# Differential attention on one core: how and when the negated row maxima reach the operands

## The chip, the cores and the metric

One NeuronCore of one Trainium2 chip runs the whole program; the other seven are idle. The metric is device time in microseconds (us), the median over executions.

## What is computed

Two layers, each of an attention-like part and a feed-forward part, with a layer norm before and after each and a residual sum. The change touches only the first part, differential attention over 8 sequences of 1024 rows with 16 heads of depth 16. The reference, cut to it:

```python
q1, q2 = _heads(x @ Wq1, ...), _heads(x @ Wq2, ...)      # k1, k2 likewise; v has depth 2 * d
s1 = jnp.einsum('bhqd,bhkd->bhqk', q1, k1) * scale
s2 = jnp.einsum('bhqd,bhkd->bhqk', q2, k2) * scale
a1 = jax.nn.softmax(jnp.where(causal, s1, neg_inf), axis=-1)
a2 = jax.nn.softmax(jnp.where(causal, s2, neg_inf), axis=-1)
comb = a1 - lam[None, :, None, None] * a2
out = jnp.einsum('bhqk,bhkv->bhqv', comb, v)
normed = (out - mu) * jax.lax.rsqrt(var + LN_EPS)        # mu, var over the last axis of out
```

All of it is in float32. Behind it follow a ternary feed-forward part, a gated convolution and a mixture of experts, which stay as they are.

## The kernel before, in words

`attend` (L585) works through T = 64 **pairs**: two heads of one sequence (index `a`), each with two maps (`mp`, for q1/k1 and q2/k2), so four blocks of 1024 x 1024 scores, causal. `ops` holds a pair's queries and keys in one of SL = 4 slots. To keep float32 precision with bf16 matmuls, queries and keys come as three bf16 parts each, and six products of parts are stacked as 6 x 16 = 96 rows (`KR`). Three more rows, 96 to 98, hold the negated row maxima, again as three bf16 parts, on the side of the queries and ones on the side of the keys: a matmul over all 99 rows gives the score less its row's maximum, and ScalarE only has to take the exponential.

The work is a pipeline over pairs. In **turn** t (the loop over t at L796, with NST = 48 steps of one score block each) TensorE computes the scores of pair t (`scores`, L772), mixed with three other things, by tables of steps:

- `PV_AT` (L624): after which step each of the 12 products of probabilities and values (`pv`, L779) comes. An entry of 48 or more falls in the next turn: 50 and 53, for the groups 10 and 11, are the steps 2 and 5 of turn t + 1.
- `RING_AT` (L622): score blocks of pair t + 2 without the maxima, over 96 rows (`max_item`, L734), from step 23 on and into the next turn. VectorE reduces each to its row maxima (`reduce_item`, L913). At step 27 the maxima of pair t + 1 are turned (`max_rows`, L757), and VectorE negates them into `mneg` (`max_row`, L936).
- Turns of finished sums (`turn_sums`, L763), which VectorE scales (`norm`, L943).

ScalarE takes the exponential of every score block (`exp_done`, L835). GpSimd (`gpsimd`, L841) does four things in an order fixed by its loop:

```python
for n, g in enumerate(DIAG):                       # DIAG = groups 4 to 11: eight masks
    if n == 0 and t >= 2: add_up(t - 2, 1); scale(t - 2, 1)
    if n == 0 and 1 <= t <= T: add_up(t - 1, 0)
    if n == SCALE_AT and 1 <= t <= T: scale(t - 1, 0)
    if n == PARTS_AT and t + 1 < T: max_parts(t + 1)
    if t < T:                                      # mask n: wait for exp_done of group g, then
        pool.affine_select(...).then_inc(masked, 1)
```

(The `if`s are put on one line here.) `max_parts` (L845) splits the negated maxima into three bf16 parts in `mpart`, in four dependent operations (L851 to L854). `scale` (L870) normalises a head pair's half, six operations with a power (L881) among them. A product with the values of a group from 4 on waits for its mask (`masked`, L785).

The sync queue (`sync`, L689) goes, in turn t: store heads of pair t - 3; wait until the products of pair t - 1 are done; load pair t + 3 into the slot that this frees (24 transfers of 64 KB at L685 and one of values at L687); wait for `mp_ready`; place pair t + 1 (six transfers of 4 KB at L694, one per part and head, from 16 partitions of `mpart` into one partition of the slot). TensorE waits for `max_placed` ahead of a pair's first score (L798) and for `loaded` of pair t + 2 at the same place (L800).

The stages around the change run in the order of `project_attend_ffn_conv_experts` (L1347). Its engines' queues pass from the projections to `attend` and from there to the feed-forward part without a barrier. During the projections the queue has loaded pair 0 only.

Of the kernel before, what the change touches and what calls it, by code (L numbers as in the profile page):

```python
# [13 lines left out]
ALU, ACT, AX = mybir.AluOpType, mybir.ActivationFunctionType, mybir.AxisListType  # L14

P = 128
B, S, E = 8, 1024, 256
H, D = 16, 16
# [5 lines left out]
GN = GT * P  # L24
# [560 lines left out]
def attend(nc, keep, first, I, C, parts, values, heads):  # L585
# [7 lines left out]
    KR = len(PARTS6) * D  # L593
    SL = 4
    T = B * H // 2
# [27 lines left out]
               51, 51, 53, 54, 55, 55, 58, 59, 60, 61, 62, 63, 66, 66, 67, 67, 68]  # L623
    PV_AT = [9, 16, 21, 24, 30, 34, 36, 37, 40, 43, 50, 53]  # L624
    COPY_AT = [37, 54]
    SCALE_AT, PARTS_AT = 2, 3

    def ring_step(t, k):

# [13 lines left out]
    with ExitStack() as ctx:  # L643
# [14 lines left out]
        stp = [m.ps(f"st{i}") for i in range(NS)]  # L658
        op = m.ps("pv")
        loaded, max_placed, o_stored = m.sems("loaded", SL), m.sems("max_placed", SL), m.sems("o_stored", 2)  # L660
        (ones_set, ring_ready, ring_read, max_joined, mp_steps, mp_ready, st_ready, exp_done, masked, pv_done, o_copied,
         norm_steps, joined, summed, scaled, head_ready) = (m.sem(n) for n in (
             "ones_set", "ring_ready", "ring_read", "max_joined", "mp_steps", "mp_ready", "st_ready", "exp_done", "masked",
             "pv_done", "o_copied", "norm_steps", "joined", "summed", "scaled", "head_ready"))
        pd = parts.rearrange("k m (t a d) n -> t k d a m n", d=D, a=2)
        vd = values.rearrange("(t a) p n -> t p a n", a=2)
        hd = heads.rearrange("(b c) p (s h n) -> b h p c s n", c=GB, s=GT, h=H // 2)
        LOADS = 16 * (2 * len(PARTS6) * 2 + 1)
        PLACED = 16 * 6

        def store(sp, t):
            q = t % 2
# [9 lines left out]
        def load(sp, t, s, piece=0, pieces=1):  # L682
            wanted = [(n, part, mat) for n, (a, b) in enumerate(PARTS6) for side, part in ((0, a), (2, b)) for mat in range(side, side + 2)]
            for n, part, mat in wanted[piece * len(wanted) // pieces:(piece + 1) * len(wanted) // pieces]:
                sp.dma_start(ops[s][n * D:(n + 1) * D, :, mat, :], pd[t, part, :, :, mat]).then_inc(loaded[s], 16)  # L685
            if piece == pieces - 1:
                sp.dma_start(va[s].rearrange("p a t v -> p a (t v)"), vd[t]).then_inc(loaded[s], 16)  # L687

        def sync(sp):  # L689
            def place(t, s):  # L690
                sp.wait_ge(mp_ready, t + 1)
                for k in range(3):
                    for a in range(2):
                        sp.dma_start(ops[s][KR + k:KR + k + 1, a, 0:2, :], mpart[a * NM // 2:(a + 1) * NM // 2, k, :]).then_inc(max_placed[s], 16)  # L694

            later = later_weights(I, C)
            for t in range(1, 3):
                load(sp, t, t)
            sp.wait_ge(ones_set, 1)
            place(0, 0)  # L700
            for t in range(T):
                if t >= 3:
                    store(sp, t - 3)
                if t + 3 < T:
                    if t:
                        sp.wait_ge(pv_done, t * NGR)
                    load(sp, t + 3, (t + 3) % SL)
                if t == 0:
                    sp.wait_ge(ones_set, 2)
                if t + 1 < T:  # L710
                    place(t + 1, (t + 1) % SL)
                if t < SL:
                    for dst, src, sem in later[t::SL]:
                        sp.dma_start(dst, src).then_inc(sem, 16)

        def tensor(pe):
# [17 lines left out]
            def max_item(t, n):  # L734
                a, item = ITEMS[n]
                k, s = RING_NO["max", t, n], t % SL
                if k >= NB:
                    pe.wait_ge(ring_read, k - NB + 1)
                one = ring[k % NB]
                for x, (mp, i, c) in enumerate(item):  # L740
                    w, diag = min(GN, (i + 1) * P - c * GN), i // HB == c
                    of, keys = ops[s][0:KR, a, mp, i * P:(i + 1) * P], ops[s][0:KR, a, 2 + mp, c * GN:c * GN + w]
                    if not diag:
                        ins = in_tiles(one[:, 0:w], of, keys)
                        continue
                    for row in range(0, P, VC):
                        for y, (start, stop, moving) in enumerate(allowed(keys, row, w)):
                            nc.tensor.matmul(one[row:row + VC, x * w + start:x * w + stop], of[:, row:row + VC], moving, start=(x == 0 and y == 0), stop=False,  # L748
                                             tile_position=(0, row))
                if diag:  # L750
                    last = one[:, 0:len(item) * w].rearrange("p (x n) -> p x n", n=w)[:, :, w - VC:w]
                    for row in range(0, P, VC):
                        ins = nc.tensor.matmul(last[row:row + VC], C["identb"][:, row:row + VC], bcast(C["mask"][:, row:row + VC].unsqueeze(1), [P, len(item), VC]),  # L753
                                               start=False, stop=True, tile_position=(0, row))
                ins.then_inc(ring_ready, 1)
# [16 lines left out]
            def scores(t, n):  # L772
                (half, j, off), (a, mp), s = GROUPS[n // 4], BLOCKS[n % 4], t % SL
                if t * NST + n >= NS:
                    pe.wait_ge(exp_done, t * NST + n - NS + 1)
                in_tiles(stp[(t * NST + n) % NS][:, off:GN], ops[s][:, a, 2 + mp, j * P:(j + 1) * P],
                         ops[s][:, a, mp, half * GN + off:(half + 1) * GN]).then_inc(st_ready, 1)

            def pv(t, g):  # L779
                half, j, off = GROUPS[g]  # L780
# [8 lines left out]
                                           start=(j == 0), stop=(j == HB * (half + 1) - 1), tile_position=(0, row))  # L789
                ins.then_inc(pv_done, 1)  # L790

            pe.wait_ge(loaded[0], LOADS)
            for n in range(NI):
                max_item(0, n)
            max_rows(0)
            for t in range(-1, T + 1):  # L796
                if 0 <= t < T:
                    pe.wait_ge(max_placed[t % SL], PLACED * (t // SL + 1))  # L798
                if t + 2 < T:
                    pe.wait_ge(loaded[(t + 2) % SL], LOADS * ((t + 2) // SL + 1))  # L800
                for n in range(NST):
                    if 0 <= t < T:
                        scores(t, n)
# [36 lines left out]

        def gpsimd(pool, between):  # L841
            done = Chain(pool, summed)
            steps, mc = Chain(pool, scaled), Chain(pool, mp_steps, 3)

            def max_parts(t):  # L845

# [4 lines left out]
                mc.link(pool.tensor_copy(mpart[:, 0], mneg[:, 0]))  # L851
                mc.link(pool.tensor_tensor(mneg[:, 1], mneg[:, 0], mpart[:, 0], ALU.subtract))
                mc.link(pool.tensor_copy(mpart[:, 1], mneg[:, 1]))
                pool.tensor_tensor(mpart[:, 2], mneg[:, 1], mpart[:, 1], ALU.subtract).then_inc(mp_ready, 1)  # L854

            def add_up(t, x):

# [26 lines left out]
                pool.wait_ge(head_ready, k + 1)  # L884

            pool.wait_ge(ones_set, 1)
            pool.memset(ops_more[KR:KR + 3, :, :, 2:4, :].rearrange("p s a m n -> p (s a) (m n)"), 1.0).then_inc(ones_set, 1)
            pool.wait_ge(ones_set, 2)
            max_parts(0)
            for t in range(T + 2):  # L890
# [19 lines left out]
        def vector(v):  # L910
# [25 lines left out]
            def max_row(t):  # L936
                k = RING_NO["rows", t, 0]
                v.wait_ge(ring_ready, k + 1)
                if t:
                    v.wait_ge(mp_ready, t)  # L940
                v.tensor_scalar(mneg[:, 0], ring[k % NB][0:NM, 0:P], -1.0, None, ALU.mult).then_inc(ring_read, 1)

            def norm(t, x):  # L943
# [29 lines left out]

        def set_first(pool):

            pool.memset(ops[0][KR:KR + 3, :, 2:4, :].rearrange("p a m n -> p a (m n)"), 1.0).then_inc(ones_set, 1)

        return Stage(m, sync, gpsimd, tensor, scalar, vector, (load_first, set_first, store, batch_stored, T))

# [1728 lines left out]
```

## Time and profile before

| | us |
|---|---|
| median of 3 runs | 3365.51 |
| lowest and highest | 3363.77, 3369.1 |
| the profiled execution, first to last instruction (span) | 3355.1 |

Of the profiled execution only the span is shown; the 10.4 us between it and the median lie before the first and behind the last instruction, or between executions. Attention takes the span from some 360 to 2047. Over the whole span TensorE is busy for 3168.1 us, VectorE for 2670.6, ScalarE for 2308.5 and GpSimd for 1764.4. Times in views are microseconds from the span's start. In a timeline each row has its start, its duration, engine, line, operation, what is written and read, the shape, the count, and in brackets the engine's idle time before it with what ended that. A matmul's row includes its drain, which overlaps its successor, so the distance between two starts tells what a matmul costs.

### The profile page before, as it was taken

Reading aid. Unit: us, or ns where it says so; the run is one execution under the profiler, and the core shown is the slowest. Engines: PE = TensorE matmul, PEld = TensorE weight load, DVE = VectorE, ACT = ScalarE, POOL = GpSimd, SP = SyncE. Lnnn points to the kernel's source line nnn. Section 1 sums busy time; section 2 is a strip of 40 time slices with the busy share of each in tenths; the row PEclk is TensorE's granted clock in tenths of the full one; section 3 lists DMA queues with packets and bytes.
Section 4 is the critical chain, followed back from the end, with each engine's and each line's share of the span. In section 5 each row is a group of like instructions: output and inputs, shape, how many; then the busy total and the mean of one; then the engine's idle time right before and its main releaser. Section 6 shows DMA issues by size and latency. Waiting matters only on the chain.

```text
span 3355.1 us, 114037 instructions
## 1 busy us (share of the span) xinstructions
PE 3168.1 (94%) x45502; PEld 2167.5 (65%) x45502; DVE 2670.6 (80%) x6068; ACT 2308.5 (69%) x4989; POOL 1764.4 (53%) x3173
## 2 busy tenths in 40 slices
PE   8999899999999999999999998999989989969987
PEld 6776455565555555555555555888877776648863
DVE  7887899999999999999999992666665548856657
ACT  5665588788778878887888886677665456635533
POOL 1441377777777777777777775111110115646652
PEclk9999899999999999999999999999999999989999
DMA  7788533333333333333333313222144115446658
GB/s 235 237 276 262 91 87 86 86 80 85 82 84 86 85 80 84 87 86 85 80 83 84 86 45 101 76 87 84 51 124 123 59 57 160 123 137 189 197 174 323
DMA packets 381497, 396.59 MB, mean 118 GB/s; under 512 B 121704, under 2 KB 294760, under 8 KB 378920
## 3 DMA queue, kind: packets, MB, share of 16 engines
q1 hardware_dynamic: 366088, 349.32, 37.7%
q0 software_dynamic: 13728, 37.83, 3.1%
q8 instruction: 362, 5.93, 0.8%
q10 hardware_dynamic: 1152, 2.14, 0.2%
q14 instruction: 167, 1.37, 0.2%
HBM read 230.29 MB, written 157.25 MB: 116 GB/s over the span
## 4 chain that ended last, share of the span: by engine, by line
PE 69%; POOL 8%; DVE 6%; SPq 5%; ACT 4%; DMA 4%; issue 3%; POOLq 0%; ACTq 0%; DVEq 0%
PE att_st L720 12%; PE att_pv L788 10%; PE att_ring L748 6%; PE att_ring L720 4%; SPq L694 4%; PE prj_qk L572 4%; PE ffn_hp L1155 3%; PE ffn_ya L1136 3%; PE ffn_hp L2236 3%; PE ffn_yo L1166 3%; PE ffn_ya L1585 2%; POOL att_orms L881 2%; DMA att_ops_more<-att_mpart 2%; PE ffn_yo L1616 2%; PE prj_v L553 2%
## 5 line engine op out<-in xcount | busy, mean ns | idle before, releaser
L835 ACT ACTIVATE att_p<-att_st 128x512 f32<-128x512 f32 (+3 forms) x3072 | 1309.2, 493 | 364.9 <-PE att_st L720 349.8
L921 DVE TENSOR_REDUCE att_mcol<-att_ring 128x1 f32<-128x512 f32 (+1 forms) x2048 | 1225.7, 649 | 89.5 <-PE att_ring L720 45.4
L720 PE MATMUL att_st<-att_ops_more 99*32 99x512 bf16 (+3 forms) x9216 | 704.2, 326 | 18.9 <-DMA att_ops_more<-att_mpart 16.7
L907 POOL TENSOR_SCALAR_AFFINE_SELECT att_p<-att_p 128x512 f32<-128x512 f32 x512 | 325.8, 637 | 323.1 <-ACT att_p L835 311.2
L788 PE MATMUL att_pv<-att_p,att_va_more 128*32 128x512 f32 (+3 forms) x4608 | 484.0, 486 | 4.3 <-POOL att_p L907 2.4
L720 PEld LDWEIGHTS att_st<-att_ops_more 99*32 99x32 bf16 x9216 | 275.0, 96 | 286.0 <-ACT att_p L835 95.4
L748 PE MATMUL att_ring<-att_ops_more 96*32 96x256 bf16 (+5 forms) x6912 | 386.3, 286 | 0.1
L720 PE MATMUL att_ring<-att_ops_more 96*32 96x512 bf16 x3072 | 320.4, 383 | 1.2 <-DMA att_va_more<-values 1.2
L753 PE MATMUL att_ring<-c_mask,c_identb 128*32 128x32 bf16 (+2 forms) x5632 | 302.8, 187 | 0.0
L720 PE MATMUL att_st<-att_ops 99*32 99x512 bf16 (+3 forms) x3072 | 239.7, 328 | 12.9 <-DMA att_ops<-att_mpart 12.6
L748 PEld LDWEIGHTS att_ring<-att_ops_more 96*32 96x32 bf16 x6912 | 174.7, 96 | 98.7 <-DVE att_mcol L921 26.4
L1001 POOL TENSOR_TENSOR ffn_rstd<-ffn_var,c_neghalf 128x4 f32<-128x4 f32 x48 | 48.4, 1008 | 355.2 <-DVE ffn_var L1266 355.1
L881 POOL TENSOR_TENSOR att_orms<-att_orms,c_neghalf 128x8 f32<-128x8 f32 x128 | 213.4, 1667 | 10.7
L753 PEld LDWEIGHTS att_ring<-c_mask,c_identb 128*32 128x32 bf16 x5632 | 179.8, 96 | 55.7 <-issue 14.3
L2124 POOL DMA_INDIRECT moe_outs<-moe_work,moe_ident_u x158 | 153.7, 973 | 108.1 <-DVE moe_ident_u L2561 78.9
L788 PEld LDWEIGHTS att_pv<-att_p,att_va_more 128*32 128x32 f32 x4608 | 142.7, 109 | 67.4 <-ACT att_p L835 16.4
L868 POOL TENSOR_TENSOR att_osum<-att_osum 128x128 f32<-128x128 f32 (+3 forms) x512 | 158.6, 310 | 40.1
L923 DVE TENSOR_REDUCE att_mcol<-att_ring 128x2 f32<-128x512 f32 x256 | 174.5, 682 | 0.9 <-PE att_ring L753 0.9
L1001 POOL TENSOR_TENSOR cnv_rstd<-cnv_var,c_neghalf 128x8 f32<-128x8 f32 x16 | 27.1, 1695 | 262.7 <-DVE cnv_var L1778 262.7
L788 PE MATMUL att_pv<-att_p,att_va 128*32 128x512 f32 (+3 forms) x1536 | 161.7, 486 | 0.0
L720 PEld LDWEIGHTS att_st<-att_ops 99*32 99x32 bf16 x3072 | 94.3, 97 | 99.0 <-issue 28.9
L2100 POOL DMA_INDIRECT moe_rows<-moe_work,moe_slot x112 | 109.7, 979 | 61.9 <-issue 31.7
(352 smaller groups left out, 7151.6 us busy)
## 6 DMA issues: line engine op xcount, KB each, us to landing
att_ops_more<-parts SPq DMA_DIRECT2D x1152, 64.0 KB, 3.0
parts<-prj_pt SPq DMA_DIRECT2D x128, 384.0 KB, 4.0
att_ops<-parts SPq DMA_DIRECT2D x384, 64.0 KB, 2.9
moe_work<-moe_rows SPq DMA_DIRECT2D x79, 261.0 KB
values<-prj_vs SPq DMA_DIRECT2D x16, 1024.0 KB, 6.5
heads<-att_ofin SPq DMA_DIRECT2D x128, 128.0 KB, 2.6
ffn_os<-heads SPq DMA_DIRECT2D x16, 1024.0 KB, 4.9
c_xw<-moe_outs SPq DMA_DIRECT2D x16, 1024.0 KB, 10.0
```

The source lines that it names most:

```text
L572: ins = nc.tensor.matmul(qk[n % 4][:], w.bitcast(F32R), xs[b][:, c].bitcast(F32R), start=(one == 0 and c == 0), stop=(one == 2 and c == EC ...
L720: ins = nc.tensor.matmul(out[row:row + VC], stationary[:, row:row + VC], moving, start=start, stop=stop, tile_position=(0, row))
L748: nc.tensor.matmul(one[row:row + VC, x * w + start:x * w + stop], of[:, row:row + VC], moving, start=(x == 0 and y == 0), stop=False, tile ...
L753: ins = nc.tensor.matmul(last[row:row + VC], C["identb"][:, row:row + VC], bcast(C["mask"][:, row:row + VC].unsqueeze(1), [P, len(item), VC]),
L788: ins = nc.tensor.matmul(op[row:row + VC, off:GN], va[t % SL][:, a, j, :], pr[:, g % R, b, off:GN], start=(j == 0), stop=(j == HB * (half ...
L835: act.activation(pr[:, g % R, b, off:GN], stp[(t * NST + n) % NS][:, off:GN], ACT.Exp, scale=SCALE).then_inc(exp_done, 1)
L868: done.link(pool.tensor_tensor(osum[:, :, :, :, 0:w], osum[:, :, :, :, 0:w], osum[:, :, :, :, w:2 * w], ALU.add))
L881: steps.link(pool.tensor_tensor(orms[:], orms[:], C["neghalf"][:, 0:2 * HB].rearrange("p (a b) -> p a b", a=2), ALU.pow))
L907: pool.affine_select(out=d, in_=d, compare_op=ALU.is_ge, fill=0.0, base=0, pattern=[[0, 4], [1, P]], channel_multiplier=-1).then_inc(maske ...
L921: ins = v.tensor_reduce(to[:, h, c, i % HB if c else i:(i % HB if c else i) + 1], of[:, 0:w], AX.X, ALU.max)
L923: ins = v.tensor_reduce(to[:, h, :, i], of[:, 0:2 * w].rearrange("p (c n) -> p c n", c=2), AX.X, ALU.max)
L2124: pool.indirect_dma_start(out=outs[:, :], out_offset=bass.IndirectOffsetOnAxis(ap=ident_u[:, i % IB, t:t + 1], axis=0), in_=yo[:, i % XB, ...
```

## The change

The slot's layout becomes `[row, side, 2a + mp, column]`, with queries on side 0 and keys on side 1, where it was `[row, a, mat, column]`. So one part of a pair's maxima is one run of 4096 elements, and one transfer places it for all four blocks (32 partitions of `mpart` into one): three transfers of 8 KB. `mp_ready` now counts all four steps of the split, and the transfer of part 0 waits for step 1, that of part 1 for step 3, that of part 2 for step 4. The loads of pair t + 3 are cut in two: 12 transfers, then the place of pair t + 1, then 12 and the values. TensorE's wait for the loads of a pair moves from the head of a turn to that pair's first maxima item (step 23). On GpSimd the split moves from before mask 3 to before mask 2, and `scale(t - 1, 0)` from before mask 2 to before mask 6.

```diff
--- before.py
+++ after.py
@@ -623,7 +623,7 @@
                51, 51, 53, 54, 55, 55, 58, 59, 60, 61, 62, 63, 66, 66, 67, 67, 68]
     PV_AT = [9, 16, 21, 24, 30, 34, 36, 37, 40, 43, 50, 53]
     COPY_AT = [37, 54]
-    SCALE_AT, PARTS_AT = 2, 3
+    SCALE_AT, PARTS_AT = 6, 2
 
     def ring_step(t, k):
 
@@ -658,15 +658,15 @@
         stp = [m.ps(f"st{i}") for i in range(NS)]
         op = m.ps("pv")
         loaded, max_placed, o_stored = m.sems("loaded", SL), m.sems("max_placed", SL), m.sems("o_stored", 2)
-        (ones_set, ring_ready, ring_read, max_joined, mp_steps, mp_ready, st_ready, exp_done, masked, pv_done, o_copied,
+        (ones_set, ring_ready, ring_read, max_joined, mp_ready, st_ready, exp_done, masked, pv_done, o_copied,
          norm_steps, joined, summed, scaled, head_ready) = (m.sem(n) for n in (
-             "ones_set", "ring_ready", "ring_read", "max_joined", "mp_steps", "mp_ready", "st_ready", "exp_done", "masked",
+             "ones_set", "ring_ready", "ring_read", "max_joined", "mp_ready", "st_ready", "exp_done", "masked",
              "pv_done", "o_copied", "norm_steps", "joined", "summed", "scaled", "head_ready"))
         pd = parts.rearrange("k m (t a d) n -> t k d a m n", d=D, a=2)
         vd = values.rearrange("(t a) p n -> t p a n", a=2)
         hd = heads.rearrange("(b c) p (s h n) -> b h p c s n", c=GB, s=GT, h=H // 2)
         LOADS = 16 * (2 * len(PARTS6) * 2 + 1)
-        PLACED = 16 * 6
+        PLACED = 16 * 3
 
         def store(sp, t):
             q = t % 2
@@ -682,16 +682,15 @@
         def load(sp, t, s, piece=0, pieces=1):
             wanted = [(n, part, mat) for n, (a, b) in enumerate(PARTS6) for side, part in ((0, a), (2, b)) for mat in range(side, side + 2)]
             for n, part, mat in wanted[piece * len(wanted) // pieces:(piece + 1) * len(wanted) // pieces]:
-                sp.dma_start(ops[s][n * D:(n + 1) * D, :, mat, :], pd[t, part, :, :, mat]).then_inc(loaded[s], 16)
+                sp.dma_start(ops[s][n * D:(n + 1) * D, mat // 2, mat % 2::2, :], pd[t, part, :, :, mat]).then_inc(loaded[s], 16)
             if piece == pieces - 1:
                 sp.dma_start(va[s].rearrange("p a t v -> p a (t v)"), vd[t]).then_inc(loaded[s], 16)
 
         def sync(sp):
             def place(t, s):
-                sp.wait_ge(mp_ready, t + 1)
-                for k in range(3):
-                    for a in range(2):
-                        sp.dma_start(ops[s][KR + k:KR + k + 1, a, 0:2, :], mpart[a * NM // 2:(a + 1) * NM // 2, k, :]).then_inc(max_placed[s], 16)
+                for k, steps in enumerate((1, 3, 4)):
+                    sp.wait_ge(mp_ready, 4 * t + steps)
+                    sp.dma_start(ops[s][KR + k:KR + k + 1, 0], mpart[:, k, :]).then_inc(max_placed[s], 16)
 
             later = later_weights(I, C)
             for t in range(1, 3):
@@ -704,11 +703,13 @@
                 if t + 3 < T:
                     if t:
                         sp.wait_ge(pv_done, t * NGR)
-                    load(sp, t + 3, (t + 3) % SL)
+                    load(sp, t + 3, (t + 3) % SL, 0, 2)
                 if t == 0:
                     sp.wait_ge(ones_set, 2)
                 if t + 1 < T:
                     place(t + 1, (t + 1) % SL)
+                if t + 3 < T:
+                    load(sp, t + 3, (t + 3) % SL, 1, 2)
                 if t < SL:
                     for dst, src, sem in later[t::SL]:
                         sp.dma_start(dst, src).then_inc(sem, 16)
@@ -736,10 +737,12 @@
                 k, s = RING_NO["max", t, n], t % SL
                 if k >= NB:
                     pe.wait_ge(ring_read, k - NB + 1)
+                if n == 0:
+                    pe.wait_ge(loaded[s], LOADS * (t // SL + 1))
                 one = ring[k % NB]
                 for x, (mp, i, c) in enumerate(item):
                     w, diag = min(GN, (i + 1) * P - c * GN), i // HB == c
-                    of, keys = ops[s][0:KR, a, mp, i * P:(i + 1) * P], ops[s][0:KR, a, 2 + mp, c * GN:c * GN + w]
+                    of, keys = ops[s][0:KR, 0, 2 * a + mp, i * P:(i + 1) * P], ops[s][0:KR, 1, 2 * a + mp, c * GN:c * GN + w]
                     if not diag:
                         ins = in_tiles(one[:, 0:w], of, keys)
                         continue
@@ -773,8 +776,8 @@
                 (half, j, off), (a, mp), s = GROUPS[n // 4], BLOCKS[n % 4], t % SL
                 if t * NST + n >= NS:
                     pe.wait_ge(exp_done, t * NST + n - NS + 1)
-                in_tiles(stp[(t * NST + n) % NS][:, off:GN], ops[s][:, a, 2 + mp, j * P:(j + 1) * P],
-                         ops[s][:, a, mp, half * GN + off:(half + 1) * GN]).then_inc(st_ready, 1)
+                in_tiles(stp[(t * NST + n) % NS][:, off:GN], ops[s][:, 1, 2 * a + mp, j * P:(j + 1) * P],
+                         ops[s][:, 0, 2 * a + mp, half * GN + off:(half + 1) * GN]).then_inc(st_ready, 1)
 
             def pv(t, g):
                 half, j, off = GROUPS[g]
@@ -789,15 +792,12 @@
                                            start=(j == 0), stop=(j == HB * (half + 1) - 1), tile_position=(0, row))
                 ins.then_inc(pv_done, 1)
 
-            pe.wait_ge(loaded[0], LOADS)
             for n in range(NI):
                 max_item(0, n)
             max_rows(0)
             for t in range(-1, T + 1):
                 if 0 <= t < T:
                     pe.wait_ge(max_placed[t % SL], PLACED * (t // SL + 1))
-                if t + 2 < T:
-                    pe.wait_ge(loaded[(t + 2) % SL], LOADS * ((t + 2) // SL + 1))
                 for n in range(NST):
                     if 0 <= t < T:
                         scores(t, n)
@@ -840,7 +840,7 @@
 
         def gpsimd(pool, between):
             done = Chain(pool, summed)
-            steps, mc = Chain(pool, scaled), Chain(pool, mp_steps, 3)
+            steps, mc = Chain(pool, scaled), Chain(pool, mp_ready, 4)
 
             def max_parts(t):
 
@@ -851,7 +851,7 @@
                 mc.link(pool.tensor_copy(mpart[:, 0], mneg[:, 0]))
                 mc.link(pool.tensor_tensor(mneg[:, 1], mneg[:, 0], mpart[:, 0], ALU.subtract))
                 mc.link(pool.tensor_copy(mpart[:, 1], mneg[:, 1]))
-                pool.tensor_tensor(mpart[:, 2], mneg[:, 1], mpart[:, 1], ALU.subtract).then_inc(mp_ready, 1)
+                mc.mark(pool.tensor_tensor(mpart[:, 2], mneg[:, 1], mpart[:, 1], ALU.subtract))
 
             def add_up(t, x):
 
@@ -884,7 +884,7 @@
                 pool.wait_ge(head_ready, k + 1)
 
             pool.wait_ge(ones_set, 1)
-            pool.memset(ops_more[KR:KR + 3, :, :, 2:4, :].rearrange("p s a m n -> p (s a) (m n)"), 1.0).then_inc(ones_set, 1)
+            pool.memset(ops_more[KR:KR + 3, :, 1].rearrange("p s h n -> p s (h n)"), 1.0).then_inc(ones_set, 1)
             pool.wait_ge(ones_set, 2)
             max_parts(0)
             for t in range(T + 2):
@@ -937,7 +937,7 @@
                 k = RING_NO["rows", t, 0]
                 v.wait_ge(ring_ready, k + 1)
                 if t:
-                    v.wait_ge(mp_ready, t)
+                    v.wait_ge(mp_ready, 4 * t)
                 v.tensor_scalar(mneg[:, 0], ring[k % NB][0:NM, 0:P], -1.0, None, ALU.mult).then_inc(ring_read, 1)
 
             def norm(t, x):
@@ -973,7 +973,7 @@
 
         def set_first(pool):
 
-            pool.memset(ops[0][KR:KR + 3, :, 2:4, :].rearrange("p a m n -> p a (m n)"), 1.0).then_inc(ones_set, 1)
+            pool.memset(ops[0][KR:KR + 3, 1].rearrange("p h n -> p (h n)"), 1.0).then_inc(ones_set, 1)
 
         return Stage(m, sync, gpsimd, tensor, scalar, vector, (load_first, set_first, store, batch_stored, T))
```

## Rows read from the trace of the kernel before

**Rows 1.** The page's chain that ended last, by line: share of the span.
```profile
PE att_st L720 12%; PE att_pv L788 10%; PE att_ring L748 6%; PE att_ring L720 4%; SPq L694 4%; PE prj_qk L572 4%; PE ffn_hp L1155 3%; PE ffn_ya L1136 3%; PE ffn_hp L2236 3%; PE ffn_yo L1166 3%; PE ffn_ya L1585 2%; POOL att_orms L881 2%; DMA att_ops_more<-att_mpart 2%; PE ffn_yo L1616 2%; PE prj_v L553 2%
```

**Rows 2.** The chain in order of time, 1000 to 1052: start, us, what.
```profile
1015.52 0.58 SPq L694
...
1019.86 1.70 DMA att_ops_more<-att_mpart
...
1021.60 0.40 PE att_st L720 x4
```

**Rows 3.** The view of the tile mpart: who waited for it (us, times), and landing.
```profile
  PE att_st L720: 29.3, 34
...
DMA to landing us min/median/max: 1.7/1.8/4.6
```

**Rows 4.** Timeline of TensorE at pairs 0, 2, 63: start, us, what [idle before].
```profile
361.44 0.62 PE L720 MATMUL att_st<-att_ops 99*32 99x512 bf16 x4 [5.53 <-DMA att_ops<-att_mpart]
...
414.00 0.40 PE L720 MATMUL att_st<-att_ops_more 99*32 99x512 bf16 x4
...
2020.36 0.40 PE L720 MATMUL att_st<-att_ops_more 99*32 99x512 bf16 x4 [0.60 <-DMA att_ops_more<-att_mpart]
```

**Rows 5.** Stretches: us, busy of PE, PEld, DVE, ACT, POOL (count), clock, DMA.
```profile
1625.30:1651.09 25.79, 25.79 (x595) 15.51 (x595) 24.42 (x47) 21.18 (x50) 19.74 (x42) 1.00 0.36 87
```

**Rows 6.** Timeline of GpSimd in the turn from 1625.30 to 1651.09.
```profile
1638.00 0.64 POOL L907 TENSOR_SCALAR_AFFINE_SELECT att_p<-att_p 128x512 f32<-128x512 f32 x1
1639.36 0.64 POOL L907 TENSOR_SCALAR_AFFINE_SELECT att_p<-att_p 128x512 f32<-128x512 f32 x1 [0.73 <-ACT att_p L835]
...
1643.59 0.64 POOL L907 TENSOR_SCALAR_AFFINE_SELECT att_p<-att_p 128x512 f32<-128x512 f32 x1
1644.18 0.28 POOL L851 CAST att_mpart<-att_mneg 32x128 bf16<-32x128 f32 x1
...
1645.77 1.32 POOL L907 TENSOR_SCALAR_AFFINE_SELECT att_p<-att_p 128x512 f32<-128x512 f32 x2
1648.59 0.64 POOL L907 TENSOR_SCALAR_AFFINE_SELECT att_p<-att_p 128x512 f32<-128x512 f32 x1 [1.50 <-ACT att_p L835]
```

**Rows 7.** Timeline of VectorE in that turn: the negation.
```profile
1640.60 0.27 DVE L941 TENSOR_SCALAR att_mneg<-att_ring 32x128 f32<-32x128 f32 x1
```

**Rows 8.** Timeline of the sync queue at the start and in that turn.
```profile
355.16 3.81 SPq L694 DMA_DIRECT2D att_ops<-att_mpart  x6
...
1628.39 14.51 SPq L685 DMA_DIRECT2D att_ops_more<-parts  x24
...
1645.84 3.83 SPq L694 DMA_DIRECT2D att_ops_more<-att_mpart  x6
```

**Rows 9.** Timeline of TensorE in that turn and the next: products with the values.
```profile
1641.68 0.60 PE L788 MATMUL att_pv<-att_p,att_va 128*32 128x512 f32 x4
...
1652.21 0.62 PE L788 MATMUL att_pv<-att_p,att_va 128*32 128x256 f32 x8
...
1653.70 0.40 PE L788 MATMUL att_pv<-att_p,att_va 128*32 128x128 f32 x8
```

**Rows 10.** The chain in order of time, 2030 to 2120.
```profile
2041.09 0.65 POOL att_p L907
2041.73 0.14 issue
...
2044.65 0.42 PE att_pv L788 x8
```

**Rows 11.** TensorE's waits at pairs 21 and 24, then stretches with its clock.
```profile
913.56 0.40 PE L720 MATMUL att_st<-att_ops_more 99*32 99x512 bf16 x4 [2.50 <-DMA att_ops_more<-att_mpart]
...
993.32 0.40 PE L720 MATMUL att_st<-att_ops 99*32 99x512 bf16 x4 [2.18 <-DMA att_ops<-att_mpart]
...
365.70:993.30 627.60, 617.98 (x14160) 364.60 (x14152) 586.99 (x1095) 506.06 (x1195) 454.97 (x966) 1.00 0.36 84
993.80:997.20 3.40, 3.40 (x52) 1.68 (x48) 1.53 (x3) 2.37 (x4) 2.83 (x10) 0.50 0.03 7
```

## The prediction

> **What bounds the kernel now.** I first read the page's chain that ended last. It runs mostly over TensorE, with 12% at the attention scores (L720) and 10% at the products with the values (L788); beside them it spends 4% on the sync queue at L694, which issues the six transfers, 2% on their landing and 2% on GpSimd's power at L881 [rows 1]. So the transfers do end last at times. The chain in order of time shows how: right behind GpSimd's split the first transfer is issued at 1015.52, the last lands at 1021.56, and only then can TensorE start the next pair's scores [rows 2]. The view of the tile `mpart` sums it up: TensorE sat idle for these landings 34 times, 29.3 us in all [rows 3].
>
> The price is better taken from starts than from idle times, as a matmul's end overlaps its successor. I call a **turn** the stretch from one pair's first score matmul to the next pair's. From pair 0 to pair 63 there are 63 turns in 2020.36 - 361.44 = 1658.92 us, 26.33 each [rows 4]. A turn at whose end nothing was waited for takes 25.79 us, with TensorE busy for all 25.79 [rows 5]. There is nothing in such a turn that TensorE could catch up in, and this decides the forecast: each microsecond for which TensorE waits inside a turn lengthens it by one, and removing all the waits can give no less than 25.79.
>
> **What the three transfers give.** Turns 0 and 1 end without a wait and take 414.00 - 361.44 = 52.56 [rows 4]. The other 61 take 1606.36, against 61 x 25.79 = 1573.2: **33.2 us** can be gained there. It is gained in full if the transfers land in time. GpSimd now splits before its third mask (it has eight per pair, numbered 0 to 7 here) instead of before its fourth. It must still wait for VectorE's negated maxima, at 1640.60 + 0.27 = 1640.87 in the turn from 1625.30 to 1651.09, after its mask 1, which ends at 1640.00 [rows 6, 7]. The four steps take 1645.77 - 1644.18 = 1.59 [rows 6], so the last part is there at about 1642.5 and not at 1645.8. The sync queue then issues one transfer behind it, 0.6 us (3.83 for six [rows 8]), and with 1.8 us to land [rows 3] the maxima are placed by 1645, six microseconds ahead of need. Twice the bytes per transfer has no row; between no dearer and the 4.6 us that the slowest landing took [rows 3], I take no dearer, and either way it is covered.
>
> The sync queue pays for the interleaving with a second half of the pair's loads that waits for the parts. Of 24 loads in 14.51 us [rows 8], twelve go out first and end some 7.3 us after 1628.4, before the parts exist; then the place; then twelve more and the values, 7.7 us, from about 1643.1 to 1651. The wait that guards them on TensorE now stands before that pair's first maxima item, at the 24th score of the next turn, some 12 us later; the landing costs nothing. The store behind them starts near 1651, and the loads behind that wait for the last product of the pair before anyway, which starts at 1653.70 [rows 9]. The fill of ones has as many elements, and the new operand order moves the same rows and columns: both at nothing.
>
> At the very start the place queues behind two pairs' loads: six issues from 355.16, 3.81 us, and TensorE waits until 361.44 [rows 4, 8]. Three issues end 1.9 us sooner: **-1.9 us**, between 0 (if the doubled transfer lands that much later) and -1.9.
>
> **What moving the scaling takes.** `scale(t - 1, 0)` moves from before mask 2 to before mask 6. Its price stands in the starts of the masks around it: 1643.59 - 1639.36 = 4.23 from the start of the mask before it to that of the mask after it, when nothing but it is between [rows 6]. Mask 5 starts at 1648.59, as soon as ScalarE's exponentials of its group are done [rows 6], so the scaling can't be sooner. Mask 6 would start at 1648.59 + 4.23 = 1652.82 and end 0.64 later, at 1653.46. Who waits for it: TensorE's product of probabilities and values for group 10, which by `PV_AT` = 50 comes after the third score of the next turn. It starts at 1652.21 [rows 9]. From a mask's end to the product that waited for it the tail shows 0.14 [rows 10], so it would start at 1653.60. **The wait is 1.39 us in every turn**, and behind it on TensorE's queue stand all the scores, on which ScalarE and then the masks depend: the whole next turn shifts, mask 5 with it, so the wait does not shrink from turn to turn. Bounds: if TensorE took the mask up 0.10 sooner and the mask counted 0.59, 1.24; if ScalarE, which has three scores' exponentials in hand when TensorE stops, let the turn make good some of it, 1.1; if mask and hand-over took 0.1 more, 1.5. I take 1.39, as both its terms have rows of their own.
>
> Mask 7 follows 0.7 later and ends near 1654.15, ahead of its product, which is pushed to 1653.70 + 1.39 = 1655.1 [rows 9]: no second wait. GpSimd's sums then begin about 1.9 later on the clock, 0.5 later within the shifted turn; they end at mask 0, which starts at 1638.00 and whose product is at 1641.68 [rows 6, 9]: covered.
>
> **The sum.** 61 turns of 25.79 + 1.39 = 27.18 make 1658.0; with 52.56 for the first two, 1710.5, against 1658.9: **+51.6**. The last turn pays its wait too, **+1.4**. After it comes a tail with no scores: mask 5 starts at 2041.09 there, mask 6 would start 4.23 later, mask 7 at 2046.01, end at 2046.65, and its product start at 2046.79 instead of 2044.65 [rows 10]: **+2.1**, which the chain hands on to the next stage. With the first pair's -1.9 the total is +53.2 us. The profiled span of 3355.1 becomes 3408.3. The median of the runs is 3365.5, 10.4 above that span, which I leave as it is: **3419 us**.
>
> One row could make the wait dearer. When TensorE had idled for 2.18 us at 993.32, its clock stood at 0.50, the 1.2 GHz level, for the next 3.40 us, in which half the work was lost, 1.7 us. Yet from 365.70 to 993.30, with a wait of 2.50 us in it, the clock was 1.00, the 2.4 GHz level [rows 11]. A page of the Trainium skill (TensorE: Matmul & The Clock Gate, the section on HAM oscillation) warns that a wait which comes back in each tile can drop the clock each time. By these rows I take no drop after waits of 1.4 us; by that rule 1.7 us would be added to each turn.
>
> **The rivals.**
> 1. The wait is absorbed and the change is faster. This needs mask 6 to end by 1652.07, so the scaling to start 1.39 us sooner or run in 2.1 instead of 3.5 us. Then the 33.2 and the 1.9 are kept and about 2 are lost in the tail: 3365.5 - 33 = **3332 us**. For it speaks that GpSimd idles 1.5 us before mask 5; against it, that the scaling stands behind that mask in program order, and that every term of the 1.39 has a row [rows 6, 9, 10]. It decides from a wait of 33.2 / 62 = 0.53 us: below this the change gains, above it loses.
> 2. Half absorbed: something in TensorE's turn gives way and the effective wait is about 0.5. Then nothing measurable happens, **3365 us**. Against it stands the 25.79 of 25.79 [rows 5].
> 3. The clock falls after each wait: 62 x 1.7 = 105 more, **3524 us**. The Trainium skill's rule named above is this case. Against it, one fall in 34 waits [rows 3, 11]. A few falls only would add 1.7 each and stay within my range.
> 4. The place is late after all. Up to 1.39 us late it costs nothing more than forecast: the masks belong to the pair before, and the wait for mask 6 shrinks by as much as the turn starts late. At 2 us late each turn costs 0.6 more, 62 x 0.6 = 37: **3456 us**. It takes a delay of some 8 us in the chain worked out above.
>
> **How the numbers follow.** Forecast 0.80, absorbed 0.10, half absorbed 0.03, clock 0.03, late place 0.04. A measurement of this kernel can tell 0.2%, 7 us, from no change. Faster is 0.10, same 0.03, slower 0.87. The range is the forecast's own: 62 turns x (1.1 to 1.5 less 1.39) is -18 to +7; the first pair adds 0 to 1.9, the spread of the runs shown (3363.8 to 3369.1) some 2, and up to five falls of the clock 8.5 above: 3401 to 3438. The rivals lie outside it, which is the fifth left out.
>
> **What would show it.** Right: TensorE's idle time before the products (L788), released by GpSimd's mask, some 1.2 to 1.4 us a turn, 75 to 85 us in all; no idle time before the first score except pair 0's; turns of 27.2 us; the last of the three transfers landing about six microseconds before its pair; mask 6 starting 4.2 after mask 5. Wrong: turns of 25.8, or mask 6 done before its product comes up, or a granted clock of 0.50 in many turns.

## The result and the profile after

The changed kernel takes 3416.6 us (median of 4, 3414.2 to 3417.8), the kernel before 3367.3 beside it: a ratio of 1.0143, 95% interval 1.0131 to 1.0156. It is 49 us slower. Its profiled execution spans 3416.0 us.

The page's chain that ended last, to be read beside [rows 1]:

```profile
PE att_st L721 12%; PE att_pv L791 11%; PE att_ring L751 6%; PE att_ring L721 4%; PE prj_qk L572 4%; PE ffn_hp L1155 3%; PE ffn_ya L1136 3%; POOL att_orms L881 3%; ACT att_p L835 3%; PE ffn_yo L1166 3%; PE ffn_hp L2236 3%; POOL att_p L907 2%; PE ffn_ya L1585 2%; PE att_ring L772 2%; PE ffn_yo L1616 2%
```

The sync queue's 4% and the landings' 2% have left the list. GpSimd's power (L881) has gone from 2% to 3%, and GpSimd's mask (L907) has entered it with 2%. The same in the waits of the whole trace (engine, line, released by: us, times, longest), and in the view of `mpart`, the counterpart of [rows 3]:

```profile
PE att_pv L791 <- POOL att_p L907: 78.3, 65, 2.6
```

```profile
  PE att_st L721: 7.1, 1
...
DMA to landing us min/median/max: 1.8/1.9/6.3
```

TensorE now waits once for a landing, at pair 0, and 65 times at a product with the values (now L791) for a mask, 78.3 us in all. One turn shows the place. First GpSimd's timeline, then TensorE's, in the turn that begins at 1204.18; they answer to [rows 6, 9]:

```profile
1201.69 0.63 POOL L907 TENSOR_SCALAR_AFFINE_SELECT att_p<-att_p 128x512 f32<-128x512 f32 x1 [1.49 <-ACT att_p L835]
1202.41 0.26 POOL L877 TENSOR_SCALAR att_od<-att_osum 128x8 f32<-128x8 f32 x1
...
1203.47 1.67 POOL L881 TENSOR_TENSOR att_orms<-att_orms,c_neghalf 128x8 f32<-128x8 f32 x1
1205.22 0.61 POOL L882 TENSOR_TENSOR att_ofin<-att_od,att_orms 128x256 f32<-128x256 f32 x1
1205.91 0.64 POOL L907 TENSOR_SCALAR_AFFINE_SELECT att_p<-att_p 128x512 f32<-128x512 f32 x1
```

```profile
1204.61 0.40 PE L721 MATMUL att_st<-att_ops_more 99*32 99x512 bf16 x4
...
1205.08 0.40 PE L721 MATMUL att_st<-att_ops_more 99*32 99x512 bf16 x4
1206.69 0.64 PE L791 MATMUL att_pv<-att_p,att_va_more 128*32 128x256 f32 x8 [1.21 <-POOL att_p L907]
1207.12 0.43 PE L721 MATMUL att_st<-att_ops_more 99*32 99x512 bf16 x4
```

Mask 5 starts at 1201.69, the scaling follows, mask 6 starts 4.22 later at 1205.91. The product of group 10 comes up behind the third score (1205.08) and starts at 1206.69, after 1.21 us of idle time. The sync queue is early, in the same turn as GpSimd's rows (compare [rows 8]):

```profile
1194.35 2.53 SPq L693 DMA_DIRECT2D att_ops_more<-att_mpart  x3
1196.92 7.09 SPq L685 DMA_DIRECT2D att_ops_more<-parts  x12
1204.05 0.43 SPq L687 DMA_DIRECT2D att_va_more<-values  x1
```

The last of the three transfers is issued from 1196.29 to 1196.88 and lands at 1198.15, six microseconds ahead of the pair's start at 1204.18. (The 1.9 us to landing in the view above count from the start of an issue, not from its end.) Finally the stretches: one turn (beside [rows 5]), the sixty turns from pair 2 to pair 62, and the same sixty of the kernel before:

```profile
1177.01:1204.18 27.17, 25.96 (x602) 15.73 (x595) 24.93 (x47) 21.27 (x51) 19.67 (x43) 1.00 0.30 78
415.74:2046.94 1631.20, 1558.86 (x35588) 942.77 (x35581) 1495.56 (x2761) 1276.49 (x3001) 1180.16 (x2521) 1.00 0.31 81
```

```profile
414.00:1994.22 1580.22, 1556.36 (x35581) 917.66 (x35581) 1479.73 (x2761) 1272.87 (x3000) 1184.53 (x2520) 1.00 0.35 83
```

1631.20 / 60 = **27.19 us a turn**, of which TensorE is idle for (1631.20 - 1558.86) / 60 = 1.21; before, 1580.22 / 60 = 26.34.

### The profile page after: what moved, and what is told of

It is laid out like the page before. It is cut to its first block, busy times and chain, and to the rows that moved or that the text cites. A ratio compares the mean times of both kernels' runs of the same rounds, so it can differ in the third digit from the quotient of the medians.

```text
span 3416.0 us, 113905 instructions
## 1 busy us (share of the span) xinstructions
PE 3180.0 (93%) x45502; PEld 2201.3 (64%) x45502; DVE 2686.5 (79%) x6068; ACT 2311.1 (68%) x4989; POOL 1758.7 (51%) x3173
## 4 chain that ended last, share of the span: by engine, by line
PE 71%; POOL 9%; ACT 7%; DVE 5%; issue 4%; DMA 2%; SPq 1%; POOLq 0%; ACTq 0%; DVEq 0%
PE att_st L721 12%; PE att_pv L791 11%; PE att_ring L751 6%; PE att_ring L721 4%; PE prj_qk L572 4%; PE ffn_hp L1155 3%; PE ffn_ya L1136 3%; POOL att_orms L881 3%; ACT att_p L835 3%; PE ffn_yo L1166 3%; PE ffn_hp L2236 3%; POOL att_p L907 2%; PE ffn_ya L1585 2%; PE att_ring L772 2%; PE ffn_yo L1616 2%
## 5 line engine op out<-in xcount | busy, mean ns | idle before, releaser
L791 PE MATMUL att_pv<-att_p,att_va_more 128*32 128x512 f32 (+3 forms) x4608 | 486.8, 487 | 60.6 <-POOL att_p L907 60.2
L907 POOL TENSOR_SCALAR_AFFINE_SELECT att_p<-att_p 128x512 f32<-128x512 f32 x512 | 321.7, 634 | 325.0 <-ACT att_p L835 313.6
L791 PEld LDWEIGHTS att_pv<-att_p,att_va_more 128*32 128x32 f32 x4608 | 145.9, 109 | 121.8 <-ACT att_p L835 70.5
L881 POOL TENSOR_TENSOR att_orms<-att_orms,c_neghalf 128x8 f32<-128x8 f32 x128 | 213.3, 1666 | 10.6
L791 PE MATMUL att_pv<-att_p,att_va 128*32 128x512 f32 (+3 forms) x1536 | 162.5, 487 | 18.1 <-POOL att_p L907 18.1
```

The source lines that it names most:

```text
L791: ins = nc.tensor.matmul(op[row:row + VC, off:GN], va[t % SL][:, a, j, :], pr[:, g % R, b, off:GN], start=(j == 0), stop=(j == HB * (half ...
L881: steps.link(pool.tensor_tensor(orms[:], orms[:], C["neghalf"][:, 0:2 * HB].rearrange("p (a b) -> p a b", a=2), ALU.pow))
L907: pool.affine_select(out=d, in_=d, compare_op=ALU.is_ge, fill=0.0, base=0, pattern=[[0, 4], [1, P]], channel_multiplier=-1).then_inc(maske ...
```

## The experiments

Each row has the mean turn over the sixty turns from pair 2 to pair 62, and the time beside runs of the kernel before on the same chip. Those runs had medians of 3358.8 to 3359.2 us; the changed kernel was timed beside 3367.3, so between the two groups ratios compare better than times.

| kernel | turn | time | ratio (95%) |
|---|---|---|---|
| before | 26.34 | 3358.8 to 3359.2 | 1 |
| changed | 27.19 | 3416.6 | 1.0143 (1.0131 to 1.0156) |
| order_back | 25.78 | 3326.8 | 0.9907 (0.9883 to 0.9931) |
| order_alone | 27.18 | 3412.3 | 1.0159 (1.0135 to 1.0183) |
| later_products | 26.12 | 3347.7 | 0.9969 (0.9959 to 0.9980) |
| scaling_at_5 | 28.23 | 3477.8 | 1.0352 (1.0327 to 1.0377) |
| scaling_at_4 | 26.12 | 3353.9 | one run |
| no_power | 25.77 | 3319.7 | one run |
| one_wait | 25.77 | 3327.1 | 0.9912 (0.9878 to 0.9946) |
| no_halves | 25.77 | 3325.1 | 0.9907 (0.9873 to 0.9940) |
| six_earlier | 25.83 | 3327.8 | 0.9910 (0.9877 to 0.9944) |
| first_place | 25.77 | 3317.2 | 0.9882 (0.9849 to 0.9915) |

**Which part costs.** The changed kernel with GpSimd's old order:

```diff
-    SCALE_AT, PARTS_AT = 6, 2
+    SCALE_AT, PARTS_AT = 2, 3
```

> The changed kernel with GpSimd's old order (SCALE_AT, PARTS_AT = 2, 3); the three transfers, their waits, the halved loads and the moved load wait stay. Theory (the whole loss is the mask behind the scaling): no wait before the products, turns of 25.8 us, the place lands 3 us ahead of its pair (last part at 20.5 in the turn, one issue and 1.9 us behind it), so about 3332 us, a ratio of 0.990 to the kernel before. Rival (the transfers, the layout or the interleaved loads carry part of the loss): turns between 26 and 27.2 us, 3350 us or more.

```profile
415.43:1962.26 1546.83, 1546.83 (x35588) 908.95 (x35581) 1472.40 (x2761) 1272.06 (x3001) 1180.32 (x2520) 1.00 0.33 85
```

1546.83 / 60 = 25.78, with no idle time of TensorE. The rest of the change gains 0.9%; the whole loss is GpSimd's order. The reverse, the kernel before with `SCALE_AT, PARTS_AT = 6, 2` and its six transfers:

> The kernel before with only GpSimd's new order (6, 2); six transfers behind one wait, as before. Theory: the split is early enough for six transfers too, the wait before the product of group 10 is the same 1.4 us, turns of 27.2 us, about 3417 us, ratio 1.014. Rival (the sync queue's part of the change costs something): faster than the changed kernel by more than 5 us. Rival (six transfers still end late): slower than the changed kernel.

```profile
417.84:2048.66 1630.82, 1558.61 (x35588) 941.07 (x35581) 1496.58 (x2761) 1276.71 (x3001) 1180.80 (x2521) 1.00 0.34 80
```

1630.82 / 60 = 27.18 us, the turn of the changed kernel, and the same waits at the same product. So there are four turns: with GpSimd's new order 27.18 with six transfers and 27.19 with three, with the old order 26.34 with six and 25.78 with three. The number of transfers makes a difference only under the old order, where the split is late; once the place is early, it makes none.

**Is it the distance from mask to reader?** The changed kernel with its reader later:

```diff
-    PV_AT = [9, 16, 21, 24, 30, 34, 36, 37, 40, 43, 50, 53]
+    PV_AT = [9, 16, 21, 24, 30, 34, 36, 37, 40, 43, 53, 54]
```

> The changed kernel with PV_AT 53, 54 for groups 10 and 11 in place of 50, 53, so the product that reads mask 6 comes 1.5 us later in TensorE's order; GpSimd keeps its new order. Theory (the price is the distance from the mask to its reader): the mask ends at 2.37 in the next turn and its reader comes up at about 2.4 to 2.6, so the wait is 0 to 0.1, turns of 25.8 to 25.9, about 3335 us. Rival (GpSimd as a whole is late, or any reader waits): turns of 26.5 or more.

```profile
413.79:1981.15 1567.36, 1567.36 (x35589) 921.55 (x35581) 1505.10 (x2761) 1282.93 (x3001) 1177.69 (x2521) 1.00 0.32 84
```

1.07 of the 1.41 us come back, but turns are 26.12, 0.34 above the free ones, where at most 0.1 was expected. The due time was mis-sized: taking the product of 0.43 us (1652.64 - 1652.21) out of step 2 lets everything before step 5 come 0.43 sooner, so the reader is due at 2.18 in the turn, not 2.6, and the mask is there at 2.51. In the trace the product starts 0.14 behind the mask's end, as in the changed kernel, so it is still the mask that it waits for. The row holds a warning too. TensorE counts as busy for all 1567.36 us although 0.34 is lost in each turn: the wait is as short as the end of the matmul before, which is counted as busy.

Then the length. This kernel leaves the power out, in this scaling and in that of the other half, ahead of mask 0, which held nothing up:

```diff
-                steps.link(pool.tensor_tensor(orms[:], orms[:], C["neghalf"][:, 0:2 * HB].rearrange("p (a b) -> p a b", a=2), ALU.pow))
```

> The changed kernel without the power of the scaling (L881, 1.67 us), so the heads are scaled by a wrong factor; GpSimd's new order stays. Theory (the wait is the scaling's length less what is free before the product): mask 6 starts 4.23 - 1.74 = 2.49 after mask 5, at 25.77 in the turn, its product takes it up at 26.55 and is due at 26.90, so no wait, turns of 25.8 us, a time like order_back's, about 3327. Rival (the position alone costs, whatever the length): turns of 27 us.

```profile
413.62:1959.84 1546.22, 1546.22 (x35588) 927.65 (x35581) 1472.21 (x2761) 1271.94 (x3001) 983.56 (x2401) 1.00 0.32 85
```

Turns of 1546.22 / 60 = 25.77. The position alone costs nothing; the position together with the length of the scaling does.

**Dose.** The scaling before mask 4 (`SCALE_AT = 4`) and before mask 5 (`SCALE_AT = 5`):

> The changed kernel with the scaling before mask 4. Theory: mask 3 starts at 17.89 in the turn, mask 4 at 17.89 + 4.23 = 22.12 and ends at 22.76, its product takes it up at 22.90 and is due at 22.52, a wait of 0.38; turns of 26.15 us, about 3350 us, with nearly none of the wait shown as idle time, since the matmul before still drains. Rival (a wait this short is absorbed): turns of 25.8 and about 3327.

> The changed kernel with the scaling before mask 5 instead of before mask 6. Theory, by the same sum as in the prediction: mask 4 starts at 21.15 in the turn, mask 5 at 21.15 + 4.23 = 25.38 and ends at 26.02, its product takes it up at 26.16 and is due at 24.17, a wait of 1.99; turns of 27.8 us, 62 x 0.6 = 37 us above the changed kernel, about 3454. Rival (any late mask costs about the same, or the wait is bounded by ScalarE's work in hand): within 10 us of the changed kernel.

```profile
418.77:1986.17 1567.40, 1556.62 (x35588) 934.16 (x35581) 1477.68 (x2761) 1271.94 (x3001) 1187.47 (x2520) 1.00 0.31 84
```

For mask 4 the sum holds: 1567.40 / 60 = 26.12 where 26.15 was expected, and a wait of 0.35 is not absorbed. Of it 0.2 shows as idle time, (1567.40 - 1556.62) / 60, more than the "nearly none" expected. For mask 5 many turns take the forecast's 27.8 (25.79 + 1.99 = 27.78), but the mean is 28.23 and the time 24 us above the forecast. The stretches of the sixty turns and of one piece in them say why (the column before the last two is the granted clock):

```profile
417.55:2111.16 1693.61, 1584.52 (x35589) 950.43 (x35581) 1477.62 (x2760) 1276.76 (x3000) 1180.31 (x2520) 0.98 0.30 77
1320.30:1323.70 3.40, 3.40 (x48) 2.31 (x44) 2.84 (x5) 2.12 (x5) 2.47 (x6) 0.52 0.34 77
```

After 16 of its waits the clock fell to its lower level, 1.2 GHz, for 3.4 us, as in [rows 11]. Half of 3.4 is 1.7, and 16 x 1.7 = 27 us is the excess, 60 x (28.23 - 27.78) = 27.

**What of the transfers' part is needed?** Two variants of `order_back`. In `one_wait` the three transfers wait for the whole split, in `no_halves` all loads go out ahead of the place:

```diff
-                for k, steps in enumerate((1, 3, 4)):
-                    sp.wait_ge(mp_ready, 4 * t + steps)
+                sp.wait_ge(mp_ready, 4 * t + 4)
+                for k in range(3):
```

> As order_back, but the three transfers wait once, for the fourth step of the split, not each for its own part. Theory: the last part is ready at 20.5 in the turn, the third transfer is issued by 22.4 and lands by 24.3, 1.4 us ahead of the pair, so turns stay at 25.8 and the time is that of order_back within 3 us; that each transfer waits for its own part is worth nothing here. Rival (landings scatter by more than 1.4 us): waits at the heads of some turns, 5 to 15 us more.

```diff
-                    load(sp, t + 3, (t + 3) % SL, 0, 2)
+                    load(sp, t + 3, (t + 3) % SL)
...
-                if t + 3 < T:
-                    load(sp, t + 3, (t + 3) % SL, 1, 2)
```

> As order_back, but all 25 loads of a pair are issued before the place, as in the kernel before. Theory: the loads end at about 17.6 in the turn, before the first part is ready at 19.2, so nothing changes, within 3 us of order_back. Rival (the place lands later behind 25 loads in flight, or the loads in two halves are what keeps the turn free of waits): turns above 25.8.

Both at 25.77 and within 2 us of `order_back`: neither a wait per part nor the halves bring any time here. The wait per part does bring a margin: over the sixty turns the last transfer lands 3.3 us ahead of its pair at the median in `order_back` and 1.3 in `one_wait`, and in one turn there only 0.1. And the kernel before with `SCALE_AT, PARTS_AT = 1, 2`, six transfers and all:

> The kernel before (six transfers, one wait, loads whole) with the scaling before mask 1 and the split before mask 2 (SCALE_AT, PARTS_AT = 1, 2). Theory: mask 1 ends at 12.9 + 4.23 + 0.64 = 17.8, ahead of its product at 18.4, the split ends at 19.3 instead of 20.5, and the place lands 1.2 us earlier; of the 33 us of waits some 6 remain, about 27 us less than the kernel before, ratio 0.992. Rival (the transfers' number matters beyond their end): less than 15 us gained. Rival (mask 1 or 2 comes too late for its product): turns above 26.

```profile
1148.11 0.64 POOL L907 TENSOR_SCALAR_AFFINE_SELECT att_p<-att_p 128x512 f32<-128x512 f32 x1
1148.83 0.25 POOL L877 TENSOR_SCALAR att_od<-att_osum 128x8 f32<-128x8 f32 x1
...
1152.33 0.64 POOL L907 TENSOR_SCALAR_AFFINE_SELECT att_p<-att_p 128x512 f32<-128x512 f32 x1
1152.92 0.28 POOL L851 CAST att_mpart<-att_mneg 32x128 bf16<-32x128 f32 x1
```

The scaling now lies between masks 0 and 1, where nobody waits, and the split starts 1.2 us sooner in the turn (1152.92 - 1135.24, the turn's start, = 17.7; in [rows 6] 1644.18 - 1625.30 = 18.9). TensorE waits 6.8 us for landings in all, 4.9 of them at pair 0, where it was 29.3, and 25.83 a turn is nearly all of the gain. With `order_back` it is a draw in time: three transfers, or a split 1.2 us sooner, do the same job.

**Pair 0's place.** As `order_back`, with the place of pair 0 ahead of pair 2's loads:

```diff
-            for t in range(1, 3):
-                load(sp, t, t)
+            load(sp, 1, 1)
             sp.wait_ge(ones_set, 1)
             place(0, 0)
+            load(sp, 2, 2)
```

> As order_back, and the place of pair 0 is issued before the loads of pair 2, not behind them. TensorE waits 5.2 to 7.1 us for this place in the runs so far, though its parts are ready at 346.3. Theory (the place sits behind the loads, on the queue and among the transfers in flight): the wait before the first score goes, the first score starts near 356, about 6 us less than order_back, ratio about 0.989. Rival (what TensorE waits for is the backlog of transfers in flight, which stays): less than 2 us gained.

The sync queue's timelines of the changed kernel and of this one, and TensorE's first scores in both:

```profile
355.01 1.92 SPq L693 DMA_DIRECT2D att_ops<-att_mpart  x3
...
362.73 0.62 PE L721 MATMUL att_st<-att_ops 99*32 99x512 bf16 x4 [7.12 <-DMA att_ops<-att_mpart]
```

```profile
343.46 1.93 SPq L693 DMA_DIRECT2D att_ops<-att_mpart  x3
345.43 13.32 SPq L685 DMA_DIRECT2D att_ops_more<-parts  x24
...
353.60 0.64 PE L721 MATMUL att_st<-att_ops 99*32 99x512 bf16 x4
```

The first score starts at 353.60 without a wait, 8.5 us sooner than in `order_back` (362.06), where 6 were expected; 1.6 of the 8.5 is a head start of this whole trace (its first load is issued at 327.18, that of `order_back` at 328.79). The kernel is the fastest of all, 1.2% below the kernel before and 8 to 10 us below `no_halves` and `one_wait`, which were timed beside it. The rival, a backlog of transfers that holds the place up wherever it stands, is excluded.

## Why the forecast held, step by step

**The wait for mask 6** was forecast at 1.39 us and turns at 27.18; they are 27.19. Mask to mask 4.22 (4.23), mask end to product 0.14 (0.14). TensorE's idle time for it, 78.3 us, lies in the 75 to 85 named ahead, and the place lands six microseconds early as forecast. `order_back` and `order_alone` show it to be the whole loss, `no_power` and `later_products` that it is the scaling's length against the distance to the reader. The turn is longer by the whole wait, as there is no slack in it; but I had argued that from TensorE's full busy time [rows 5], and `later_products` shows that full busy time can hide 0.34 us. What shows it is that `order_back`, `one_wait`, `no_halves` and `no_power`, where no wait is left, all take 25.77 to 25.78, and that 1.39 on top of this is the measured turn.

**The 33 us of the transfers' waits** are gained: the sixty turns of `order_back` are 1580.22 - 1546.83 = 33.4 shorter than those of the kernel before. Masked by the new wait they can't be seen in the changed kernel's time. Doubled transfers land in 1.9 us at the median, where the kernel before had 1.8; the single ones of `six_earlier` take 2.1, so over the turns the doubled size costs next to nothing, as forecast.

**The first pair** was wrong, in sign too: forecast 1.9 us sooner, measured 362.73 - 361.44 = 1.3 later. The three issues did end 2.0 sooner (at 356.93, before at 358.97), but the last landing took until 362.7. It is hardly scatter. From the first issue of this place to the first score, the eight kernels with three transfers behind the loads take 6.4 to 7.8 us, and the three with six take 5.2 to 6.3. The sum had taken a doubled transfer as no dearer than a single one, by the view of the turns; here, among the loads, the three cost 1.4 us more than the six (355.01 to 362.73 is 7.72, 355.16 to 361.44 is 6.28). What I had left out is the work in flight: 25 + 25 loads had been issued since 328.6, the last eight of the queries' and keys' and one of the values were still on their way at 355.01, and from 340 to 362.7 the share of the transfer engines' time in use stands at 1.04, so they were all in use:

```profile
340.00:362.70 22.70, 12.53 (x181) 4.21 (x173) 15.39 (x29) 0.00 (x0) 1.39 (x4) 0.50 1.04 132
```

In `first_place`, where the share is 0.14 from 343.4 to 348.0, the same three transfers take 4.4 us from first issue to last landing (343.46 to 347.87) and not 7.7. So they land sooner where the transfer engines are nearly free; one pair of traces shows it. Why three land later than six there is open: it can be their size, or the next loads, which go out 2 us sooner behind three (356.97 against 359.01); no run separates the two.

**The two ends.** The last full turn, pair 62 to 63, took 24.85 and not 27.18, 2.3 less: no later pair's maxima blocks are left in it (449 matmuls where a full turn has 602), and my count took it as a full one. In the kernel before this turn took 26.14, so the changed kernel is 1.3 faster in it where the count had it 1.0 slower. From pair 63 to the next stage's first matmul it is 2104.44 - 2071.79 = 32.65, before 2048.25 - 2020.36 = 27.89, so +4.8 where +1.4 and +2.1 were forecast. Two falls of the clock lie in it, worth up to 1.7 us each, where the clock of the kernel before stayed at 1.00 from 2020.36 to 2048.25:

```profile
2075.40:2078.80 3.40, 3.40 (x36) 1.59 (x31) 0.97 (x3) 2.92 (x6) 2.94 (x8) 0.50 0.74 270
2099.30:2102.70 3.40, 3.38 (x24) 2.13 (x24) 0.72 (x3) 0.60 (x1) 3.18 (x7) 0.50 0.00 0
```

Without them it would be between +1.4 and +4.8, so how well the forecast's 3.5 fits can't be told. Whether the waits brought them on or they would have come anyway is open.

**The sum.** By the span it is +60.9 against the forecast's +53.2: +56.2 by the feed-forward part's start and 4.7 more in stages which the change doesn't touch. By the medians it is +49.3. The 10.4 us that I left between span and median were for the most part not time outside the span: in the changed kernel's profiled run the time is 3417.8 for a span of 3416.0, 1.8 apart. The profiled execution of before was some 8 us quicker than its median. The forecast of the span, 3408.3, is 7.7 below the measured 3416.0, and this error and that of the 10.4 us cancel for the most part: that the median of 3416.6 lies within 3 us of 3419 is in part luck. The mechanism doesn't rest on it; the turn of 27.19 against 27.18 does not use either.

**The clock**, rival 3, did not decide: over the sixty turns with a wait of 1.4 us the granted clock is 1.00, in the row of the result. Rivals 1, 2 and 4 are excluded by the turns. Yet what rival 3 stood for comes in this kernel one step further on: with waits of 1.99 us in `scaling_at_5` the clock falls in 16 of sixty turns. A page of the Trainium skill (TensorE: Matmul & The Clock Gate, on HAM oscillation) warns of a wait which comes back in each tile and drops the clock each time; the trace of `scaling_at_5` agrees in part, as the falls come back, but after 16 of sixty waits and not after each.

## What to carry to other kernels

Before moving an operation in an engine's fixed order, list what stands behind it there and when each is read, and compare the length of the operation with that margin. Here a 3.5 us scaling that nobody waits for was put ahead of a mask that is read 1.4 us after it could be done, and it cost more than the transfers' waits had. An engine at 53% of the span, as GpSimd here, can still be late: look for its idle stretches (between masks 0 and 1, or after mask 1), and put the long operation there. And where a place must come early, look first at what stands ahead of it, in the queue, among the transfers in flight and on the engine that makes its data: a split 1.2 us sooner gave as much as half the number of transfers, one line moved at the start gave 8 to 10 us more, and a wait per part gave no time.

## What the runs showed of the hardware

A wait of 1.4 us once a turn, sixty times over, never lowered TensorE's clock; one of 2.0 us lowered it 16 times in sixty, each for 3.4 us at 1.2 GHz. The length of a wait alone does not decide: in the kernel before one of 2.50 us left the clock at 1.00, one of 2.18 us was followed by 0.50 [rows 11].

The place of pair 0 behind the loads took 7.7 us from its first issue to its last landing with three transfers of 8 KB (355.01 to 362.7) and 6.2 with six of 4 KB (355.16 to 361.4), although the three were issued in half the time. The share of the transfer engines' time in use was 1.04 from 340 to 362.7 with the three. Where it was 0.14 (`first_place`), the three took 4.4. Fewer and larger transfers did not land sooner there.

A count of TensorE as busy in the whole of a stretch does not prove that nothing is waited for: 0.34 us in each turn of `later_products` are lost in 1567.36 us that all count as busy.
